# A graph-attention kernel: edge tiles in groups of eight, and one pair of gathers in eight made in an earlier stage

### What is the reference?

```python
Q = (h @ Wq).reshape(n, H, HD)          # n = 3125, H = 8, HD = 32
K = (h @ Wk).reshape(n, H, HD)
V = (h @ Wv).reshape(n, H, HD)
score = jnp.einsum('ehd,ehd->eh', K[src], Q[dst]) / np.sqrt(HD) + edge_bias
m = jax.ops.segment_max(score, dst, num_segments=n)
ex = jnp.exp(score - m[dst])
denom = jax.ops.segment_sum(ex, dst, num_segments=n)
attn = ex / denom[dst]
out = jax.ops.segment_sum(attn[:, :, None] * V[src], dst, num_segments=n)
```

### What was edited?

A group holds eight tiles instead of four, so its sums stay in PSUM over four pairs and are added to `ACC` once. Indices are copied for each pair, two columns at a time, seven pairs ahead instead of six. In `adjacency` GpSimd gathers the last pair of each of the first 25 turns of the ring (50 of 416 gathers) into one buffer, and the sync engine's queue stores each of these pairs in DRAM; in `attention_edges` it loads them from there in order, and GpSimd gathers the other seven pairs of these turns, and all eight of the last.

```diff
 ET = -(-E // P)
-ETP = ET + 4
+ETP = ET + 8
 GT = 2
 GTURN = 8
-QT = 2 * GT
+PAIRS = 4
+QT = PAIRS * GT
 NQUAD = -(-ET // QT)
-QTURN = GTURN // 2
+QTURN = GTURN // PAIRS
+FULL = NQUAD // QTURN - 1
+AHEAD_PAIRS = (7,)
+assert FULL == NT
 GPACK = 512
...
 
-SOFTWARE = (["amax_kv_in"] + [f"kv_in{r}" for r in range(GTURN)] +
+SOFTWARE = (["amax_kv_in", "pair_in"] + [f"kv_in{r}" for r in range(GTURN)] +
             [f"scattered{layer}_{g}" for layer, count in ((0, NGRP), (1, UNITS)) for g in range(count)] +
...
         shifted, table_out, table_in = sem("shifted"), sem("table_out"), sem("table_in")
+        pair, pair_out = sb("pair_ahead", [P, GT, KVW]), sem("pair_out")
         last_made = [sem(f"last_made{b}") for b in range(2)]
...
 
+            def keep_pair(i):
+                sp.wait_ge(k["pair_in"], 16 * GT * (i + 1))
+                sp.dma_start(a["pairs"][at(i)].squeeze(0), pair[:]).then_inc(pair_out, 16)
+
             def fill(slots_, i):
...
                     window(TURN * i + b, b, i)
+                keep_pair(i)
                 fill(slots[0], i)
...
                     window(TURN * i + b, b, i)
+                keep_pair(i)
                 fill(slots[1], i - FILLS)
...
                     window(TURN * i + b, b, i)
+                keep_pair(i)
             for b in range(TURN):
...
             sp.wait_ge(shifted, 32)
+            sp.wait_ge(pair_out, 16 * FULL)
             sp.wait_ge(table_in, 16)
...
             pool.partition_all_reduce(mostall[:], k["MOST"][:], P, ALL_MAX).then_inc(all_ready, 1)
+            for v in range(FULL):
+                if v:
+                    pool.wait_ge(pair_out, 16 * v)
+                for j in range(GT):
+                    t = GT * (GTURN * v + AHEAD_PAIRS[0]) + j
+                    pool.indirect_dma_start(pair[:, j, :], None, a["kv"], bass.IndirectOffsetOnAxis(
+                        ap=k["SRC"][:, t:t + 1], axis=0)).then_inc(k["pair_in"], 16)
 
...
     RING = GTURN
-    SOON = RING - 2
+    SOON = RING - 1
     with ExitStack() as s:
...
         kv = [sb(f"kv_pair{r}", [P, GT, KVW]) for r in range(RING)]
-        idx = [sb(f"gather_idx{v}", [P, QT], I32) for v in range(QTURN)]
+        idx = [sb(f"gather_idx{r}", [P, GT], I32) for r in range(RING)]
         rrow, ONES = k["R"][:].rearrange("p n d -> p (n d)"), GT * P
...
         kv_in, idx_ready = [k[f"kv_in{r}"] for r in range(RING)], sem("idx_ready")
-        tally = sem("tally")
+        tally, kv_ahead = sem("tally"), sem("kv_ahead")
         oh_ready, turned, oht_ready, q_ready = sem("oh_ready"), sem("oh_turned"), sem("oht_ready"), sem("q_ready")
...
         def quad(i, r):
-            return QTURN * i + r // 2
+            return QTURN * i + r // PAIRS
+
+        def tile_in(r, j=0):
+            return GT * (r % PAIRS) + j
 
...
 
+        @block.sync
+        def _(sp):
+            def step(v, r, i, first):
+                if not first:
+                    sp.wait_ge(wv_ready, RING * (i - 1) + r + 1)
+                for j in range(GT):
+                    sp.dma_start(kv[r][:, j, :], a["pairs"][at(v), :, j, :].squeeze(0)).then_inc(kv_ahead, 16)
+
+            for c, r in enumerate(AHEAD_PAIRS):
+                step(c, r, 0, True)
+            with sp.Fori(1, FULL) as i:
+                for c, r in enumerate(AHEAD_PAIRS):
+                    step(len(AHEAD_PAIRS) * i + c, r, i, False)
+
         @block.gpsimd
...
             def step(u, r, i, first):
-                if r % 2 == 0:
-                    pool.wait_ge(idx_ready, quad(i, r) + 1)
-                    pool.sem_inc(tally, 1)
+                pool.wait_ge(idx_ready, u + 1)
+                pool.sem_inc(tally, 1)
                 for j in range(GT):
-                    c = GT * (r % 2) + j
                     pool.indirect_dma_start(kv[r][:, j, :], None, a["kv"], bass.IndirectOffsetOnAxis(
-                        ap=idx[r // 2][:, c:c + 1], axis=0)).then_inc(kv_in[r], 16)
-
-            over_pairs_of_tiles(pool, step)
+                        ap=idx[r][:, j:j + 1], axis=0)).then_inc(kv_in[r], 16)
+
+            turns = pool.value_load(k["GTURNS"][0:1, 0:1], min_val=FULL + 1, max_val=NG // QTURN - 2)
+            own = [r for r in range(RING) if r not in AHEAD_PAIRS]
+            for r in own:
+                step(r, r, 0, True)
+            with pool.Fori(1, FULL) as i:
+                for r in own:
+                    step(RING * i + r, r, i, False)
+            with pool.Fori(FULL, turns) as i:
+                for r in range(RING):
+                    step(RING * i + r, r, i, False)
 
...
                 t, _, _, _ = quad_of(nc, ENG.DVE, k["GROUPS"], quad(i, r))
-                dve.tensor_copy(idx[r // 2 % QTURN][:], k["SRC"][:, at(t, QT)]).then_inc(idx_ready, 1)
+                dve.tensor_copy(idx[r % RING][:], k["SRC"][:, at(t + tile_in(r), GT)]).then_inc(idx_ready, 1)
 
...
 
-            def step(u, r, i, first):
+            def step(u, r, i, first, ahead):
                 q = r % 2
-                dve.wait_ge(kv_in[r], 16 * GT * (i + 1))
+                if r not in AHEAD_PAIRS:
+                    dve.wait_ge(kv_in[r], 16 * GT * (i + 1))
+                elif ahead:
+                    dve.wait_ge(kv_ahead, 16 * GT * (i + 1))
+                else:
+                    dve.wait_ge(kv_in[r], 16 * GT * (i - FULL + 1))
                 dve.wait_ge(q_ready, u + 1)
...
                     weigh(u - 1, (r - 1) % RING)
-                if r % 2 == 0:
-                    fetch(i, r + SOON)
+                fetch(i, r + SOON)
                 dve.wait_ge(prod_ready, u + 1)
...
                                   ALU.add).then_inc(red_ready, 1)
-                if r % 2 == 0 and not (first and r < 4):
-                    accumulate(quad(i, r) - 2, r // 2 % 2, u)
+                if r % PAIRS == 2 and not (first and r < PAIRS):
+                    accumulate(quad(i, r) - 1, 1 - r // PAIRS % 2, u)
 
...
             dve.sem_inc(acc_done, 2)
-            for r in range(0, SOON, 2):
+            for r in range(SOON):
                 fetch(0, r)
-            n = over_pairs_of_tiles(dve, step)
+            n = dve.value_load(k["GTURNS"][0:1, 0:1], min_val=FULL + 1, max_val=NG // QTURN - 2)
+            for r in range(RING):
+                step(r, r, 0, True, True)
+            with dve.Fori(1, FULL) as i:
+                for r in range(RING):
+                    step(RING * i + r, r, i, False, True)
+            with dve.Fori(FULL, n) as i:
+                for r in range(RING):
+                    step(RING * i + r, r, i, False, False)
             weigh(RING * n - 1, RING - 1)
-            accumulate(QTURN * n - 2, 0, RING * n)
             accumulate(QTURN * n - 1, 1, RING * n + 2)
...
                     ins = act.activation(dist[q][:, j, :], where[:, at(row), :].squeeze(1), ACT.Square, scale=-1.0,
-                                         bias=column(k["DSTW"], c + (GT * q + j)))
+                                         bias=column(k["DSTW"], c + tile_in(r, j)))
                 ins.then_inc(dist_ready, 1)
...
                     ins = act.activation(wv[r % 4][:, j, D:VW], red[q][:, j, :], ACT.Exp, scale=1.0 / math.sqrt(HD),
-                                         bias=column(k["BIAS"], t + (GT * q + j)))
+                                         bias=column(k["BIAS"], t + tile_in(r, j)))
                 ins.then_inc(exp_ready, 1)
...
             def sum_up(u, g, r, weighed):
-                h, q = r % 2, r // 2 % 2
+                h, q = r % PAIRS, r // PAIRS % 2
                 pe.wait_ge(wv_ready, weighed)
...
                     mm = pe.matmul(pA[q][:, 0:VWC], oh[r][:, j, :], wv[r % 4][:, j, :], start=(h == 0 and j == 0),
-                                   stop=(h == 1 and j == GT - 1))
+                                   stop=(h == PAIRS - 1 and j == GT - 1))
                 mm.then_inc(sums_ready, 1)
...
                 if not (first and r < 2):
-                    sum_up(u - 2, quad(i, r) - 1, (r - 2) % RING, u - 1)
+                    sum_up(u - 2, quad(i, r - 2), (r - 2) % RING, u - 1)
 
...
 
-SCRATCH = [("groups", (GK * P,), I32), ("adj", (NW, NQ, WD, QS), U16), ("kv", (NT * P, KVW), F32), ("slots_in", (NSLOT + 3 * BT, D), F32), ("slots_out", (NSLOT + 3 * BT, D), F32)]
+SCRATCH = [("groups", (GK * P,), I32), ("adj", (NW, NQ, WD, QS), U16), ("kv", (NT * P, KVW), F32), ("pairs", (FULL * len(AHEAD_PAIRS), P, GT, KVW), F32), ("slots_in", (NSLOT + 3 * BT, D), F32), ("slots_out", (NSLOT + 3 * BT, D), F32)]
 
```

### What does the profiler show before the change?

One profiled execution on the slowest core, in us unless ns is written; L12 is line 12 of the kernel. 1 busy time (PEld: TensorE's weight loads), 2 busy tenths in 40 slices (PEclk: granted clock), 3 DMA queues, 4 the chain that ended last, 5 costly groups with the idle time before them and its releaser, 6 DMA issues. The chain is left out here.

```text
span 2335.0 us, 43565 instructions
## 1 busy us (share of the span) xinstructions
PE 1975.6 (85%) x10581; PEld 1568.1 (67%) x10582; DVE 1361.5 (58%) x3030; ACT 1149.8 (49%) x2412; POOL 822.6 (35%) x827
## 2 busy tenths in 40 slices
PE   8677777688888888879985694999999889999995
PEld 4334433466666666558875583899899777888884
DVE  7678877799999999873455335447505455111111
ACT  3277866677777777522323342445555433222221
POOL 3200000677777777420000766440230403041243
PEclk9899999899999999989995797999999999999998
DMA  4445542577777777410001774535333535565664
GB/s 160 105 165 197 183 153 84 161 202 204 202 203 203 202 205 201 124 49 0 3 0 36 249 205 139 135 104 141 100 104 112 187 124 206 198 232 200 214 220 146
DMA packets 158073, 353.73 MB, mean 151 GB/s; under 512 B 23459, under 2 KB 111464, under 8 KB 154152
## 3 DMA queue, kind: packets, MB, share of 16 engines
q1 hardware_dynamic: 104504, 205.27, 27.0%
q0 software_dynamic: 42960, 137.28, 20.8%
q10 hardware_dynamic: 10528, 10.23, 1.3%
HBM read 267.62 MB, written 77.99 MB: 148 GB/s over the span
## 5 line engine op out<-in xcount | busy, mean ns | idle before, releaser
L1116 POOL DMA_INDIRECT kv_pair<-kv,gather_idx x416 | 418.9, 1007 | 139.7 <-issue 96.6
L3511 PE MATMUL ge_p<-ge_y_high,ge_counts_wide 128*128 128x256 f32 (+1 forms) x1250 | 321.2, 296 | 3.7 <-ACT ge_counts_wide L2802 1.7
L1229 PE MATMUL p_edge_q<-QX_kept,onehot_turned 128*128 x840 | 244.6, 414 | 77.6 <-ACT onehot_turned L1191 75.7
L3511 PE MATMUL ge_p<-ge_y_low,ge_counts_wide 128*128 128x256 f32 (+1 forms) x1250 | 305.8, 284 | 0.0
L1229 PEld LDWEIGHTS p_edge_q<-QX_kept,onehot_turned 128*128 128x128 f32 x840 | 143.7, 191 | 175.3 <-issue 161.2
L3511 PEld LDWEIGHTS ge_p<-ge_y_high,ge_counts_wide 128*128 128x128 f32 x1250 | 240.3, 192 | 7.7 <-DVE R_kept L3007 2.4
L3511 PEld LDWEIGHTS ge_p<-ge_y_low,ge_counts_wide 128*128 128x128 f32 x1250 | 240.7, 193 | 1.3
L975 PE MATMUL adj_p<-adj_onehot_src,adj_onehot_key 128*128 128x416 f16 x1030 | 211.4, 351 | 32.4 <-DVE adj_onehot_src L928 12.9
L1239 PE MATMUL p_sums<-R_kept 128*128 128x265 f32 x832 | 220.4, 387 | 0.0
L3637 PE MATMUL ge_p<-ge_y,ge_pack 128*128 128x256 f32 x928 | 210.7, 386 | 9.9 <-ACT ge_column_sums L2900 6.2
L2802 ACT CAST ge_counts_wide<-ge_counts 128x1664 fp32r<-128x1664 uint16 (+1 forms) x100 | 152.6, 1527 | 122.6 <-PE ge_p L3511 121.5
(11 more groups left out here) (647 smaller groups left out, 3707.4 us busy)
## 6 DMA issues: line engine op xcount, KB each, us to landing
ge_pack<-experts SPq DMA_DIRECT2D x29, 2052.0 KB, 8.5
ge_counts<-adj SPq DMA_DIRECT2D x400, 104.0 KB, 2.3
adj<-R_kept SPq DMA_DIRECT2D x100, 208.0 KB, 1.9
slots_in<-R_kept SPq DMA_DIRECT2D x10, 896.0 KB, 3.6
slots_out<-R_kept SPq DMA_DIRECT2D x10, 896.0 KB, 3.9
experts_rows<-slots_in SPq DMA_DIRECT2D x30, 256.0 KB, 3.1
ge_column_sums<-slots_in SPq DMA_DIRECT2D x30, 256.0 KB, 6.2
slots_out<-experts_y ACTq DMA_DIRECT2D x29, 256.0 KB, 2.8
```

The costliest lines, as they stand in the source:

```text
L1116: pool.indirect_dma_start(kv[r][:, j, :], None, a["kv"], bass.IndirectOffsetOnAxis(ap=idx[r // 2][:, c:c + 1], axis=0)).then_inc(kv_in[r], 16)
L1229: mm = pe.matmul(pQ[q][:, j, 0:QW], oht[q][:, j, :], QX[:, at(span), :].squeeze(1), start=True, stop=True)
L3511: mm = pe.matmul(bank[:, off:off + D], wide[parity][:, j * P:(j + 1) * P], part[:, at(m), :].squeeze(1), start=opening and off == 0 and pa ...
```

### How fast was the old version?

| | |
|---|---|
| time, median of 3 runs (lowest, highest) | 2340.78 us (2335.99, 2341.13) |
| the profiled execution: its time, its span | 2336.8 us, 2335.0 us |
| span: PE, VectorE (DVE), ScalarE (ACT), GpSimd (POOL) busy | 85%, 58%, 49%, 35% |
| 520 to 620 us (edges): PE, DVE, ACT, POOL busy | 85.14, 91.59, 73.21, 76.56 us |
| DVE's addition to `ACC` (L1140), of 64 partitions, mean of one; two for a group | 429 ns |
| DVE waiting at L1140 for the sums of TensorE, in the edge stage | 29.0 us, 45 times |
| DVE waiting for gathered rows at L1149 | 8.3 us, 6 times |
| DVE's index copy (L1133), mean of one | 170 ns |

### What was expected?

The prediction took a loop through VectorE's addition of sums to bound the edge stage, 521 us, with GpSimd no longer binding: 2341 - 24 + 5, about 2322 us, range 2298 to 2342.

### What happened to the run time?

Slower: a run takes 1.4% more time than it did.

The changed kernel took 2370.26 us (median of 4 runs, 2368.57 to 2372.11) against 2338.52 us before in the same runs: ratio 1.0136, 95% interval 1.0118 to 1.0153, slower by 32 us. The profiled execution has a span of 2366.8 us.

What follows compares the result with a forecast made beforehand.

Steps and rivals of the forecast that it cites:

- 24 us saved in the edge stage: Attention's edge stage: 52 rounds of eight tiles at 10.0 us make 521 us, about 24 us less than now.
- 52 groups instead of 104: Edge stage: VectorE adds sums 52 times instead of 104, 0.87 us each; its own work then makes 489 us.
- GpSimd stops binding once 50 gathers leave the stage: Edge stage: 366 gathers at 1.31 us make 479 us, so GpSimd no longer sets the pace.
- A loop stays, of 10.0 us for eight tiles: Edge stage: reduction, exponentials, spreading, summing (4.9 us), then VectorE's addition (0.87 us) and two steps (2 x 2.13 us); 521 us.
- TensorE at full clock throughout: Edge stage: clock not mentioned; spreading was counted at 1.15 us and summing at 1.06 us.
- 5 us for the count-matrix stage: Count-matrix stage: allowance of 5 us for the moved gathers with their stores and reloads.
- the rival of 2367 us: Count-matrix stage: each of 50 gathers holds up VectorE's half-precision one-hots for 1.0 us, 50 us more; slower had chance 0.13.

### Why was the prediction wrong?

The forecast was 2322 us, from 24 us saved in the edge stage and 5 us lost in the count-matrix stage; measured were 2370 us. **The main cause is that the edge stage, which was to become 24 us shorter, became 31 us longer: groups of eight tiles add one turn of eight pairs (21 us); the pace, held by VectorE's waits at the addition, became no better, 21.0 us for eight pairs before and after; and in seven rounds of four pairs TensorE's granted clock fell to a mean of 0.86 and the round took 12.2 us instead of 10.8 (10 us).** With only the extra turn removed, the kernel took 2347.1 us (ratio to before 1.0052, 1.0032 to 1.0072); with the addition also moved one pair later, 2288.2 us (0.9794, 0.9776 to 0.9812).

- *"52 groups instead of 104."* This step failed first. The number of groups comes from the data: the last group of eight starts at destination 3070, its padding is counted up to 3199, and so it is wider than a span, is processed twice, and makes 53 groups, 27 turns where there were 26. The profile after shows it as 216 products and 382 gathers. Cutting the group's end at the last real destination gave back 23 us.
- *"GpSimd stops binding once 50 gathers leave the stage."* Right: it then waits 113 us for index copies (43 us before). But that was worth nothing by itself. With the gathers moved in the kernel before, groups of four unchanged, the time was 2336.5 us (ratio 1.0005, 0.9992 to 1.0018). GpSimd's 416 x 1.31 us = 545 us and VectorE with its waits for the sums, 208 x 2.63 us = 547 us, stood at the same length, so removing one left the other.
- *"A loop stays, of 10.0 us for eight tiles."* There is such a loop, and it is what the waits come from: with the additions one pair later they fell from 54.5 to 3.4 us, and the kernel became 59 us faster. But the path round it and its size were wrong. The forecast let ScalarE take up the reduction that the loop needs at once, and counted the addition with two VectorE steps (5.1 us, at 2.13 us a step, which no row shows), one ScalarE step (2.7 us) and TensorE's spreading and summing (2.2 us). In a round of 10.75 us after the change, the addition and one VectorE step take 2.8 us, since the reduction that counts is the next one behind the addition; ScalarE stands idle for it (1.27 us), and then goes through two steps in series, 5.5 us from that reduction to the spreading; spreading, summing and the next addition's start take 2.5 us. Rounds of 10.28 us alternate with these, so the loop takes 10.52 us on average and not 10.0, and 52 x 10.52 us is 547 us, what 104 groups took before. Halving the additions (0.87 us each) saved VectorE work and no time: its waits for the sums went from 33.4 us in 104 additions to 57.4 us in 54.
- *TensorE at full clock throughout* was a term put at nothing, without being named. Of the rounds after the change, seven have a mean granted clock of 0.86, at the lower of TensorE's two levels (1.2 and 2.4 GHz) for a part, and take 1.45 us more than the rounds of 10.75 us, which begin in the same way: 10 us. With the additions one pair later TensorE no longer stands idle for 1.9 us at a time, the clock is 1.00, and these rounds are gone.
- *"5 us for the count-matrix stage", and the rival of 2367 us in which gathers hold up the one-hots.* The measured time is close to the rival's, for another reason. VectorE's one-hots went from a median of 429 to 431 ns, the stage took 292.2 us against 292.6 us, and the loss is wholly in the edge stage, where the last product starts 31 us later. The Trainium skill ("SBUF — State Buffer", the box in the section "SBUF: two separate sides") says that while VectorE runs an operation in a two-port mode, GpSimd cannot write descriptors, so that the DMA seems blocked. This trace fits that: the gathers beside the one-hots have a median of 1064 ns and a maximum of 1915 ns, against 946 and 1712 ns in the edge stage, and the one-hots are no dearer. That such a lock is the reason, no run shows. GpSimd had time to spare there, and waited 221.7 us for its buffer to be stored.

The idea of the change was sound: with the loop open, the gathers ahead are worth 45 us (2288.2 us with them, 2332.7 us with all 416 in the edge stage, where VectorE waits 84.0 us for gathered rows). The Trainium skill ("Perfetto Trace Analysis", "Optimization Strategy") advises to find the gaps of the engine in question, and what they wait for. The trace agrees: between 520 and 920 us VectorE was busy 364.5 us before and 338.9 after, and the gap to explain was the one before the addition, not the busy share.

### What carries over to other kernels?

Where two limits are equal, removing one shows nothing until the other is opened: walk the waits round until the circle closes, with what each engine is still busy with when its input arrives, and try first whether a consumer can be placed one step later in its engine's order, which here cost no instruction and gave 59 us with the gathers moved. Before a round on the timeline is taken for the typical one, list the lengths of all rounds: here the mean pace hid seven slow rounds among others as fast as before. When work is regrouped, count the groups, spans and turns anew on the data, padding included, since one group too many can cost a whole turn.

### What did the runs show of the hardware?

The count-matrix stage took 50 more gathers and 25 stores in its stride: DMA went from 0.50 to 0.81 busy and from 190 to 286 GB/s between 140 and 250 us, stores of the count matrix landed in a median of 3.5 us instead of 1.9 us, and the stage was no longer. In the edge stage TensorE's mean granted clock from 520 to 920 us was 1.00 before, 0.98 after, and 1.00 again with the additions one pair later. After the change it fell for a part of seven rounds, in which single matmuls of the sums took up to 650 ns instead of 388; TensorE had stood idle for 1.86 us a little earlier in each, as it also had in rounds in which the clock stayed at full speed. The lower clock cost 1.45 us a round.
